# Fused two-layer transformer kernel on one Trainium2 core: reordered start, reordered hand-over between stages, and two more drains

## The diff under test

At the start, POOL writes one `key_ones` behind the copies of batch 0's second tile and five behind those of batch 1's second tile; `T` of batch b waits for `min(b + 1, 3)` of them. The identity and two weight pieces of the modulation are loaded right behind the rope table. Batch 1's projections stand ahead of batch 0's stacks, its rope and copies right behind them, its stacks ahead of `mT` of batch 0 and four of its maxima right behind it. Ahead of layer 1, the queries of batch 1 move from steps 13 and 16 to steps 10 and 12 of the dense loop's last part. At the end of the dense tiles of layer 1, `sD` moves one tile on, `sb` moves into the first expert blocks, the first three register loads stand at the last three dense products instead of ahead of the first `xt`, and `twice(0)` stands ahead of the first gather of gate rows. POOL drains also behind the scatters of blocks 7 and 11.

```diff
     [
-        'stq 1 0 0; stq 1 0 1; stq 1 1 0; stq 1 1 1; stk 1 0 0; stk 1 1 0; mx 1 0; mx 1 4; mx 1 5; mx 1 6; mx 1 7; mx 1 8; norm 2; xT 2; norm 3; mx 1 9',
+        'mx 1 7; mx 1 8; norm 2; xT 2; norm 3; mx 1 9',
...
-        tile(5, [("r5",), ("sA", 5)], [("sB", 5), ("sA", 6)], [("sD",)])
-        tile(6, [("sl",)], [("sB", 6), ("sb",)])
+        tile(5, [("r5",), ("sA", 5)], [("sB", 5), ("sA", 6)], [])
+        tile(6, [("sl",), ("sD",)], [("sB", 6)])
...
         inputs(1)
+        job("sb", banks=[])
         job("warm", 1, banks=[4])
...
-        tiles = {4: (0, 0), 5: (0, 1), 13: (1, 0), 16: (1, 1)}
+        tiles = {4: (0, 0), 5: (0, 1), 10: (1, 0), 12: (1, 1)}
...
     for j in range(TB):
+        job("qk", 0, 1, j)
+    for j in range(TB):
         stack(0, 0, j)
-        job("qk", 0, 1, j)
+        for kind in ("rope", "copies"):
+            job(kind, 0, 1, j, banks=[])
...
     values(0, 1)
+    listed(0, "stq 1 0 0; stq 1 0 1; stk 1 0 0; stq 1 1 0; stq 1 1 1; stk 1 1 0")
     job("mT", 0, 0)
-    for j in range(TB):
-        for kind in ("rope", "copies"):
-            job(kind, 0, 1, j, banks=[])
+    listed(0, "mx 1 0; mx 1 4; mx 1 5; mx 1 6")
...
-            job("copies", 1, 1, 1, banks=[])
...
                     load_small("rope")
-            for i in (1, 2):
-                load_wmod(0, i)
-            load_small("identb")
+                    load_small("identb")
+                    for i in (1, 2):
+                        load_wmod(0, i)
...
+            first_experts = [("bg", (7,)), ("bu", (6,)), ("bu", (7,))]
...
+                if kind in ("bg", "xd", "bu") and (kind, key) in first_experts:
+                    pe.wait_ge(expert_ready, 1)
+                    load_expert(first_experts.index((kind, key)))
...
-                        pe.wait_ge(key_ones_ready, 3 if L == 0 else 6 if b == 0 else 9)
+                        pe.wait_ge(key_ones_ready, min(b + 1, 3) if L == 0 else 6 if b == 0 else 9)
...
-            for q in range(3):
-                key_ones(q, 0, slice(0, NKV[0]))
-            key_ones(1, 0, slice(NKV[0], 8))
-            key_ones(1, 1, slice(0, 8))
-            key_ones(2, 1, slice(0, 8))
...
+                    if t in (1, 3):
+                        pool.wait_ge(stack_ready, t + 1)
+                    if t == 1:
+                        key_ones(0, 0, slice(0, NKV[0]))
+                    elif t == 3:
+                        for q in (1, 2):
+                            key_ones(q, 0, slice(0, NKV[0]))
+                        key_ones(1, 0, slice(NKV[0], 8))
+                        key_ones(1, 1, slice(0, 8))
+                        key_ones(2, 1, slice(0, 8))
...
+                    twice(0)
...
-                    for i in range(2):
-                        twice(i)
+                    twice(1)
...
-                    if i == NBLK - 5:
+                    if i in (NBLK // 3, NBLK // 2, NBLK - 5):
                         gp.drain()
```

More of the change, by code:

```diff
@@ L276, in maxima, with listed @@
             job("mp", L, b, banks=[])
-    def beside(L, b, u, first):
-        for item in ORDER[L][NH * b + 2 * u + 1 - first].split("; "):
+    def listed(L, text):
+        for item in text.split("; "):
             if not item:
@@ L302, in beside @@
                 job(kind, L, t, *rest)
+    def beside(L, b, u, first):
+        listed(L, ORDER[L][NH * b + 2 * u + 1 - first])
         if L == 1 and b in (1, 2) and first and u < 6:
@@ L1323, in _ @@
                     i, = key
-                    if i == 0:
-                        pe.wait_ge(expert_ready, 1)
-                        for e in range(3):
-                            load_expert(e)
                     pe.wait_ge(xtw_ready, i + 1)
```

## What the kernel has to compute

```python
mod = (silu(c) @ wmod).reshape(4, 6, 1, 256)          # per layer
h = layernorm(x) * (1 + ca) + sa
x = x + ga * attention(h)      # layer 0: 16 query heads, 4 key/value heads
                               # layer 1: 16 heads each; head size 16, causal, rope
h = layernorm(x) * (1 + cb) + sb
x = x + gb * ffn(h)
# ffn of layer 0: 8 experts of width 176, all computed, top 2 of 8 weighted,
#                 plus sigmoid(h @ w) * shared expert of width 704
# ffn of layer 1: shared base gate/up/down of width 896; each of 8 experts adds
#                 low-rank (64) corrections to gate, up and down; top 2 of 8:
g = h @ base_gate + h @ gate_A[e] @ gate_B[e] * 0.25
u = h @ base_up + h @ up_A[e] @ up_B[e] * 0.25
t = silu(g) * u
o = t @ base_down + t @ down_A[e] @ down_B[e] * 0.25   # times routing weight, summed
```

## Where the time went without the edit

| | |
|---|---|
| median of three runs | 693.73 us (693.51 to 694.10) |
| the profiled execution's own time | 693.12 us |
| its span, first to last instruction | 691.3 us |
| PE busy / VectorE busy / ScalarE busy / GpSimd busy | 614.2 / 484.7 / 350.3 / 303.3 us |
| mean granted TensorE clock | 0.953 of full |

### Its profile

One profiled execution on the slowest core, in us unless ns is written; L12 is line 12 of the kernel. 1 busy time (PEld: TensorE's weight loads), 2 busy tenths in 40 slices (PEclk: granted clock), 3 DMA queues, 4 the chain that ended last, 5 costly groups with the idle time before them and its releaser, 6 DMA issues. The chain is left out here.

```text
span 691.3 us, 13234 instructions
## 1 busy us (share of the span) xinstructions
PE 614.2 (89%) x4814; PEld 502.9 (73%) x4814; DVE 484.7 (70%) x948; ACT 350.3 (51%) x613; POOL 303.3 (44%) x366
## 2 busy tenths in 40 slices
PE   5647999979999989999789989797997999999994
PEld 4535677758888767787657766586885899989993
DVE  1685788586765678467676956756794788888882
ACT  2333655445544353743538564435673566566661
POOL 7331211026444357243614522010475677777744
PEclk9776999999999999999899999999998999999998
DMA  8329000000000000000520001068576766776740
GB/s 292 91 64 379 5 2 3 3 0 3 0 1 1 0 1 1 1 1 2 190 102 2 2 2 34 17 233 306 189 270 205 231 176 190 208 190 175 207 120 6
DMA packets 23372, 67.50 MB, mean 98 GB/s; under 512 B 5179, under 2 KB 10075, under 8 KB 22797
## 3 DMA queue, kind: packets, MB, share of 16 engines
q0 software_dynamic: 9952, 31.01, 15.6%
q1 hardware_dynamic: 13357, 35.65, 14.5%
HBM read 50.70 MB, written 16.66 MB: 97 GB/s over the span
## 5 line engine op out<-in xcount | busy, mean ns | idle before, releaser
L1265 PE MATMUL psum<-hT_split,wgu_split 128*128 128x512 f32 x408 | 101.5, 398 | 1.6 <-issue 1.3
L1265 PEld LDWEIGHTS psum<-hT_split,wgu_split 128*128 128x128 f32 x408 | 74.8, 188 | 17.6 <-issue 2.4
L2119 POOL TENSOR_TENSOR wgu_split<-expert_weights,wgu_split 128x512 fp32r<-128x512 f32 (+1 forms) x34 | 43.8, 1288 | 87.5 <-ACT wgu_split L1514 87.5
L1396 ACT ACTIVATE arena<-psum 96x1024 bf16<-96x1024 bf16 (+4 forms) x80 | 61.6, 811 | 36.7 <-PE psum L1161 15.4
L1478 ACT ACTIVATE arena<-psum 128x768 f32<-128x768 f32 x64 | 51.5, 809 | 49.0 <-PE psum L1211 48.6
L1367 PE MATMUL psum<-down_wide_high,hidden_split 128*128 128x320 f32 x322 | 75.6, 320 | 0.2 <-DVE hidden_split L1990 0.2
L1745 DVE TENSOR_REDUCE arena<-psum 128x2 f32<-128x512 f32 (+1 forms) x96 | 61.0, 685 | 19.3 <-PE psum L1180 19.1
L1282 PE MATMUL psum<-wd_split,hidden_split 128*128 128x256 f32 (+1 forms) x408 | 59.6, 296 | 1.0 <-DVE hidden_split L1864 1.0
L1230 PE MATMUL psum<-arena 128*32 128x256 f32 (+1 forms) x1024 | 51.1, 343 | 7.6 <-ACT arena L1478 5.7
L1282 PEld LDWEIGHTS psum<-wd_split,hidden_split 128*128 128x128 f32 (+1 forms) x408 | 53.1, 191 | 2.7 <-issue 2.0
L1367 PEld LDWEIGHTS psum<-down_wide_high,hidden_split 128*128 128x128 f32 x322 | 52.8, 189 | 0.5 <-issue 0.5
(11 more groups left out here) (217 smaller groups left out, 1515.3 us busy)
## 6 DMA issues: line engine op xcount, KB each, us to landing
expert_weights<-in_wgu SPq DMA_DIRECT2D x1, 4224.0 KB, 12.3
lora_rows_dram<-lora_rows_out SPq DMA_DIRECT2D x8, 512.0 KB, 5.1
lora_b<-in_wb SPq DMA_DIRECT2D x8, 448.0 KB, 4.4
gate_rows_dram<-base_rows_out SPq DMA_DIRECT2D x8, 448.0 KB, 4.9
up_rows_dram<-base_rows_out SPq DMA_DIRECT2D x7, 448.0 KB, 3.2
expert_weights<-in_wmod SPq DMA_DIRECT2D x6, 512.0 KB, 7.9
expert_weights<-in_wd SPq DMA_DIRECT2D x1, 2176.0 KB, 18.5
expert_weights<-in_wbase SPq DMA_DIRECT2D x1, 1792.0 KB, 9.2
```

Of the source, the lines that this page charges most:

```text
L1265: last = mm(pb, wgs[:, n % 2, w, c, int(kind == "u"), :], hTs[:, d, c, :], start=t == 0, stop=t == len(terms) - 1)
L1396: nc.scalar.activation(dst, src, ACT.Copy).then_inc(done[kind], 1)
L2119: gp.tensor_tensor(wgs[:, n % 2, 1, :, :, 0:nr], wgu0[:, :, :, i * P:i * P + nr], wgs[:, n % 2, 0, :, :, 0:nr].bitcast(F32), ALU.subtract)\
```

## A guess before measuring

PE was taken to bound the expert blocks, VectorE's sequence the start. Start −16.4, before layer 1 −3.2, hand-over −0.1, drains +0.3 sum to −19.4: 693.1 to 673.7 us, median 0.6 higher, 674.3; range 667.5 to 685.

## Timing with the edit

Run time went down by 1.4%.

The changed kernel takes 684.18 us (median of four runs, 682.28 to 685.32) against 693.62 us for the kernel before (693.2 to 694.1): a ratio of 0.986, 95% interval 0.9838 to 0.9881, so 9.4 us are won, with 8.3 to 11.2 us as the ends of the interval. That is inside the range of 667.5 to 685 us, 9.9 us above the forecast of 674.3, and outside the 668 to 680 us that the prediction gave to the forecast's own cases. The profiled execution took 683.54 us, with a span of 681.7 us.

What follows compares the result with a forecast made beforehand.

Steps and rivals of the forecast that it cites:

- A: The start, up to `xT` of batch 2: −16.4 us, between −12 and −18.
- B: Before layer 1: batch 1's queries moved earlier end the waits at the stack copies, −3.2 us, between −1 and −4.17.
- C: Hand-over from dense tiles to expert blocks: moved register loads, `sb` and `twice(0)`, −0.1 us, between −0.9 and +1.2.
- D: Two new drains among expert blocks cost 3.6 us, the tail regains 3.3: +0.3 us, between −3.3 and +10.6.
- third gap: At the start, VectorE's wait for batch 1's stacks before batch 1's maxima goes: −5.02 us.
- First gap: At the start, VectorE's 7.48 us idle before the second tile's `xn` shrinks with memsets behind the copies: −6.34 us.
- Second gap: At the start, VectorE's idle time before `mt` is filled by batch 1's ropes: −6.04 us.
- contention: At the start, ropes on VectorE run slower beside POOL's copies: +1.0 us charged.
- second rival: Start: PE's stacks at low clock and ScalarE's copies come last, only the memsets' 6.34 us stay: 684.4 us, chance 0.11.
- the fixed length of the drains: Drains among expert blocks each take 7.47 us, +10.6 in place of +0.3: 684.6 us, chance 0.12.
- the drains are nearly free: New drains among expert blocks cost almost nothing and the tail's gain stays: 670.7 us, chance 0.10.
- The slower one: Drains amid the expert blocks also wait for gathers in flight; at 16 us in the queue, 697.8 us, chance 0.03.

Runs made afterwards that it cites:

- early_stacks: The change without its two new drains, with batch 1's stacks ahead of batch 0's last four maxima on PE: 677.27 us, ratio 0.9787.
- start_alone: The kernel before with only the change's edits of the start: 679.84 us, ratio 0.9808.
- drains_alone: The kernel before with the two new drains and nothing else: 696.29 us, ratio 1.0049.
- the ladder: The change with drains behind blocks 2, 3, 4, 6, 9, 13 and 18 instead of 7, 11 and 18: 693.17 us in one run.
- one_drain: The whole change without its two new drains, only the one behind block 18 left: 679.62 us, ratio 0.9803.

## Afterwards

### Why the prediction was right and where it was wrong

The direction held, and so did the range; the forecast's 674.3 us missed the 684.2 us measured by 9.9. That the range held is luck: it reached to 685 for the sake of two rivals at 684.5 us, and neither of them happened. The forecast's own cases, 668 to 680 us, were also drawn too narrow from their terms: with A at its end of −12, B at −1, C at +1.2 and D as forecast they reach 693.7 − 12 − 1 + 1.2 + 0.3 = 682.2 us, and D's own end lies 10 us above that. The 9.9 us are mostly two steps, the third gap of part A (2.9 us) and the drains of part D. Step by step:

- **First gap (−6.34 us): right.** `xn` starts at 10.67 us; the rows of ones alone win 5.6 us (3.7 to 7.6), 6.8 in the profile.
- **Second gap (−6.04) and contention (+1.0): right.** No gap stands before `mt` at 26.30 us, 4.8 us earlier than before, where the prediction's terms up to there give 4.7. The third rope, beside copies and a memset, took 22.41 − 18.36 = 4.05 us and the fourth 3.78.
- **Third gap (−5.02): the step that failed in part A.** "PE and ACT make the stacks while DVE does batch 0's 12 maxima" overlooked that these maxima go through the same PE and the same banks: PE can't reach the stacks before VectorE has freed banks. 3.07 us of gaps remained, and early_stacks shows that the order of the stacks against the maxima moves them (22.1 against 23.2 us), though no place tried removes them. A came to −13.5 us at `xT` of batch 2, −13.3 by start_alone, not −16.4. It is near the mechanism of the second rival, in which PE's stacks and ScalarE's copies hold DVE up, at a third of its price; but what PE's rows show ahead of the stacks is the wait for banks, and the stretch is as long (23.1 us) in the second profile of the change, where the low clock of the rival came only at 43.6 us.
- **Part B (−3.2): right where it acts, and not seen in whole runs.** It is 3.2 us at the end of the stacks in each profile that has it, though the loop cost about 1.0 us and not the 0.3 charged (12.1 against 13.1 us at the `T` ahead of the stacks). In whole runs it is 0.6 us alone (−0.9 to 2.5) and 1.1 us beside A by the medians. That layer 1's dense products would run on as before, as the prediction's sum assumes, failed: see the next item.
- **Part C (−0.1)**: the two things it weighs were there in size, 0.9 us won at the first `xt` and 1.2 us lost to `sb`. Besides them the dense products of layer 1 lose 1.3 us, a term that the prediction does not have (16.0 us earlier at the first of them, 14.8 at the last). Here the last product waits 0.96 us for a bank: ScalarE's copy, which frees it, was idle for 4.10 us until the store of the tile before had landed. In the second profile of the same kernel the wait is another one, 1.30 us for a bank that VectorE frees (`base_rows_out`, 487.27 us). One of these two waits (0.92 to 1.30 us) stands in all nine profiles of kernels with A and B together, and in none of the five of the others. So the loss comes with A and B together and not with C, though C may move it; why, no run shows.
- **Part D (+0.3): the step that failed most.** It came to +5.0 us in the profile (8.0 lost from the third block to the last, 3.0 won back at the end of the span), to +2.5 us in the second profile of the same kernel (5.5 − 3.0), and to 3.4 to 4.6 us between whole runs with and without the two drains. The lengths, 4.5, 2.2 and 2.9 us, were nearly right for the first (4.4) and short for the others (3.5 and 3.3; the second was 2.3 and 2.2 us in two other profiles). In POOL's queue they took 7.9, 7.2 and 5.1 us, where about 6, 4 and 5 had been named. Wrong was the cover: 2.2 us of it were counted, POOL's idle 0.67 us among them, and 1.5 are there, since POOL's next gather starts 0.71 us behind a drain; a second drain of 2.2 us, forecast to cost nothing, still made PE wait 0.71 us in drains_alone. And the low clock was not in the sum: from `xt` of block 12 to steady blocks the shift goes from 11.6 to 10.2 us, 1.4 us, and behind the second stop from 8.0 to 6.6. The tail's gain, 3.3 forecast, was 2.7 at the last scatter and 3.0 at the end of the span.

Of the rivals, the fixed length of the drains falls: the same instruction ends 1.3 to 7.8 us beyond its scatter. That the drains are nearly free falls by drains_alone. The slower one, with drains of 14 us, was far off. The first two had given 684.5 us, and the kernel ended there by neither.

The Trainium skill's sentence that a drain waits for the engine to go fully idle ("PSUM — Partial Sum Buffer", section "Engine vs sequencer instructions") can be held against the ladder and the other drains. If the record of the scatter is the engine's work, a drain would end with it; it ended 1.3 to 7.8 us later, the more the more DMAs had gone before. The measurement decides: on GpSimd something that the record does not show is waited for. What it is was not told apart.

### What to carry to other kernels

A drain on GpSimd was the longer here the more indirect DMAs had been issued since the last one, and it is owed in any case, at the end if not before. Of none, one and three among the blocks, one was the fastest. It pays to take it where the engine has real slack, and slack is what remains between its last product and the reader, not the idle time of its timeline. When work is moved into an engine's waits, look whether what that engine works on there goes through the same queue and the same banks as what is moved. And where PE has no slack, a stop of 2 to 3 us is to be priced with the low clock that can follow it, 1.4 us here.

### What was not expected of the hardware

- A drain of POOL's queue ends about 2 us + 0.06 us per indirect DMA since the last drain behind the last DMA's record, 7.5 us at 88 and 7.8 at 92. At the end of the program, with n = 4, it is 1.3 us.
- Behind PE's waits of 2.88 and 2.08 us amid dense work the granted clock stood at 0.51 and 0.50 in one window of 2 us and between in its neighbours (0.63; 0.81 and 0.83), and each cost 1.4 us more. The low clock followed seven of the eight waits of 2.0 to 2.9 us at a drain in four profiles, not the one of 2.02 us in the ladder, and none of the four of 0.7 to 1.6 us.
- The clock also differs between kernels whose work at that place is the same: in the first projections (9 to 15 us) it was 1.00 in one_drain, 0.72 and 0.71 in start_alone, and `xT` of the second tile came at 13.66 and at 15.79 us. Runs of one kernel spread by 2 to 8 us; such stretches may be one source of it.
- POOL's memset on 3 partitions at 21.28 us was not free for the rope beside it. Its two-input instruction took 0.49 us as when alone, the cast behind it 0.79 us where 0.33 us is usual when POOL is idle. The memset ended at 22.23 us and the cast 0.18 us later, and the same durations stand in nine of the ten profiles with the new start; in the tenth (early_stacks) the memset began longer before the cast, which took 0.51 us and ended 0.18 us behind it as well:

```profile
21.09 0.49 DVE L1744 TENSOR_TENSOR arena<-arena 128x320 f32<-128x320 f32 x1
21.62 0.79 DVE L1745 CAST arena<-arena 128x320 bf16<-128x320 f32 x1
```

The Trainium skill ("SBUF — State Buffer", section "Who interferes with whom") says that a cast can enter a mode in which it contends with GpSimd, and that the one that starts later is held. The second row agrees, as the first does with the rule on two-input instructions that the prediction named. By that rule the prediction took the memset to cost the rope nothing; it left out the casts, and the memset cost one of them 0.46 us.
